# Storing the first expert pass in slot order, gathering it by token, and moving the second normalisation into the loop of spans

### What does this kernel compute?

```python
x = hidden_states                                   # (2, 2048, 128), float32
x = x + 0.5 * ffn(layernorm(x), Wr, br, W1, b1, W2, b2)     # first pass, 8 experts
x = x + attn(layernorm(x), Wq, Wk, Wv, Wb, Wdec, Wmix, ...)
x = x + 0.5 * ffn(layernorm(x), Wr, br, W1, b1, W2, b2)     # second pass

def ffn(x):   # top-1 routing, C = 4096 / 8 = 512 places for each expert
    probs = softmax(x @ Wr + br); idx = argmax(probs); gate = max(probs)
    # the first 511 tokens of an expert are kept, the others add nothing
    h = relu(expert_in @ W1[e] + b1[e]); eo = h @ W2[e] + b2[e]
    return eo brought back to the order of the tokens, times gate

def attn(hs): # 4 heads of 32, chunks of 32 tokens
    q, k, v = silu(causal_conv4(hs @ Wq.T)), ...k, ...v
    beta, gamma, mix = sigmoid(hs @ Wb.T), sigmoid(hs @ Wdec.T), sigmoid(hs @ Wmix.T + mix_bias)
    o_d = delta_rule_chunkwise(l2norm(q), l2norm(k), v, beta)   # a 32x32 triangular solve for each chunk
    ema = running average of v with decay gamma
    o = (1 - mix) * o_d + mix * ema
    return (rmsnorm(o) * onorm_w) @ Wo.T
```

### Which lines change?

The results of the first pass are stored by SyncE in slot order, one plain DMA for each expert (`eout_d`); after the last store GpSimd gathers them by token, 32 indirect DMAs of one tile each in the order of the spans, with a new index `gidx` (a dropped token reads a row of zeros). Loading the rows of expert 4 and later waits for `rows_used` and not for the scatter of an earlier expert. Residual, statistics and normalisation of the attention's input are done span by span: spans 0 and 1 ahead of the loop, spans 2 and 3 within it (`residual_stats`, `normalise`, `turn_pair`, `take_turned`); the square root and reciprocal become a rough reciprocal root on ScalarE and one Newton step on VectorE. In a span's projections the gates come first, ahead of q, k and v, and their spreading is split in three (`spread_beta`, `spread_decay`, `spread_mix`). ScalarE's and VectorE's loops over the spans are unrolled. The zeroing of `token_rows` is issued after the fills of the second pass's rows. Not in the cut diff: new semaphores, the waits renumbered for the gates' new place, and ScalarE's `take`, which follows the new order.

```diff
--- before.py
+++ after.py
...
+        gidx = sb("gidx", [P, NT], U32)
...
+        XN = TT[:, 3 * NT * D // 4:].rearrange("p (r t d) -> p r t d", r=2, t=TG)
...
                     fill_rows(1, 2 * CAP * e + CAP * h, e, sem("zeroed_second"))
+            for e in range(E):
+                sp.dma_start(back_v[:, SL * e:SL * e + SL, :], zero_row.unsqueeze(1).to_broadcast([P, SL, D])).then_inc(sem("back_zeroed"), 16)

             def ffn_io(k):
...
                 def load_rows(e):
-                    if e >= 4:
-                        sp.wait_ge(s["returned"][e % 4], 16 * SL * (k * E // 4 + e // 4))
+                    if e >= 4 and k:
+                        sp.wait_ge(s["returned"][e % 4], 16 * SL)
+                    if e >= 4 and not k:
...
+
+                def store_results(e):
+
+                    sp.wait_ge(s["eout_ready"], e + 1)
+                    sp.dma_start(eout_d[CAP * e:CAP * e + CAP, :].rearrange("(p s) d -> p (s d)", s=SL),
+                                 EO[e % 4].rearrange("p s d -> p (s d)")).then_inc(s["stored"][e % 4], 16)
+                if k == 0:
+                    for e in range(4, E):
+                        load_w1(e)
+                        load_rows(e)
+                        store_results(e - 4)
+                    for e in range(E - 4, E):
+                        store_results(e)
+                    return
                 for e in range(4, E):
                     load_w1(e)
...
                                      gate_d[s, 3 * H + h:3 * H + h + 1, b * 512:b * 512 + 512].broadcast_to([CH, 512])).then_inc(sem("left_in"), 16)

-            def spread_gates(s):
-
-                sp.wait_ge(sem("proj_taken"), NP * s + 8)
+            def spread_beta(s):
+
+                sp.wait_ge(sem("proj_taken"), NP * s + 2)
                 sp.dma_start(gate_d[s].rearrange("r (b l) -> r b l", b=B), EM[0:GR, :, s * 512:s * 512 + 512]).then_inc(sem("gates_stored"), 16)
                 sp.wait_ge(sem("gates_stored"), 16 * s + 16)
                 if s:
                     sp.wait_ge(sem("beta_turned"), s)
...
+
+            def spread_decay(s):
+
                 if s:
                     sp.wait_ge(sem("averaged"), s)
                 for n, dst in ((1, gb), (0, ga)):
                     for h in range(H):
                         sp.dma_start(dst[CH * h:CH * h + CH].rearrange("p b l -> p (b l)"),
                                      gate_d[s, H * n + h:H * n + h + 1, :].broadcast_to([CH, B * 512])).then_inc(sem(("ga_in", "gb_in")[n]), 16)
+
+            def spread_mix(s):
+
                 if s:
                     sp.wait_ge(sem("em_mixed"), s)
                 for h in range(H):
...
                 for s in range(SG):
+                    spread_beta(s)
+                    spread_decay(s)
                     if s:
                         spread_left(s - 1)
-                    spread_gates(s)
+                    spread_mix(s)
                 spread_left(SG - 1)
...
                 if k == 0:
-                    pool.wait_ge(sem("back_zeroed"), 16 * E)
+                    for r in range(4):
+                        pool.wait_ge(s["stored"][r], 16 * E // 4)
+                    pool.wait_ge(sem("rest_zeroed"), 16)
+                    for grp in turns:
+                        for t1 in range(grp * TG, grp * TG + TG):
+                            g.indirect_dma_start(QNT[:, place_of[1][t1], :], None, eout_d,
+                                                 bass.IndirectOffsetOnAxis(ap=gidx[:, t1:t1 + 1], axis=0)).then_inc(sem(f"gathered_{grp % (NG // B)}"), 16)
+                    return
+                pool.wait_ge(sem("back_zeroed"), 16 * E)
                 for e in range(E):
                     pool.wait_ge(s["eout_ready"], e + 1)
                     for c in range(SL):
...
                         tr(ps[n % 4][:, 0:P], wsc[n] if n < 3 * KT else woraw, ident[:, :]).then_inc(w_turned, 1)

-            def turn_group(s, g, r):
-
-                pe.wait_ge(s["xn_ready"], g * TG + TG)
-                if not (isinstance(g, int) and g < 2):
-                    pe.wait_ge(s["xnT_taken"], g - 1)
-                for k in range(TG):
-                    last = tr(ps[4 + 2 * r][:, P * k:P * k + P], XN[:, r, k, :], ident[:, :])
-                last.then_inc(s["xn_turned"], 1)
+            def turn_pair(s):
+
+                if not (isinstance(s, int) and s < 1):
+                    pe.wait_ge(sem("proj_taken"), s * NP)
+                for r in range(2):
+                    pe.wait_ge(sem("xn_ready_a"), s * 2 * TG + (r + 1) * TG)
+                    passed()
+                    for j in range(TG):
+                        last = tr(ps[r][:, P * j:P * j + P], XN[:, r, j, :], ident[:, :])
+                    last.then_inc(sem("xn_turned_a"), 1)
...
-            def project(s, first, part):
-                for n in part:
+            def project(s):
+                pe.wait_ge(sem("xnT_taken_a"), s * 2 + 2)
+                for n in range(NP):
                     kind, b = n // 2, n % 2
-                    if n >= 4 or not first:
+                    if n >= 4:
                         pe.wait_ge(sem("proj_taken"), NP * s + n - 3)
-                    if kind < 3:
-                        for j in range(KT):
-                            last = mm(ps[n % 4][:, :], cw[:, kind * KT + j, :], XNT[:, b, ds(s * 512 + j, 512)],
-                                      start=j == 0, stop=j == KT - 1)
-                    else:
+                    if kind == 0:
                         passed()
                         last = mm(ps[n % 4][0:GR, :], gw[:, :], XNT[:, b, ds(s * 512 + KT - 1, 512)],
                                   start=True, stop=True)
+                    else:
+                        for j in range(KT):
+                            last = mm(ps[n % 4][:, :], cw[:, (kind - 1) * KT + j, :], XNT[:, b, ds(s * 512 + j, 512)],
+                                      start=j == 0, stop=j == KT - 1)
                     last.then_inc(sem("proj_done"), 1)
...


-            s = {n: sem(f"{n}_a") for n in ("xn_ready", "xnT_taken", "xn_turned")}
-
-            for n in range(NG):
-                turn_group(s, n, n % 2)
-                if n == 1:
-                    pe.wait_ge(s["xnT_taken"], 2)
-                if 1 <= n < 7:
-                    project(0, True, [n - 1])
-            project(0, True, range(6, NP))
-            pe.wait_ge(s["xnT_taken"], NG)
+            turn_pair(0)
+            project(0)
+            turn_pair(1)
             gram(0, True)
             q_sums(0, True)
             with pe.Fori(0, SG - 1) as i:
-                project(i + 1, False, range(6))
+                project(i + 1)
                 join_first(i)
-                project(i + 1, False, range(6, NP))
                 join_second(i)
                 gram(i + 1, False)
+                turn_pair(i + 2)
                 q_sums(i + 1, False)
+
...
+                        act.wait_ge(sem("proj_taken"), s * NP + 4)
                         a(sqq, KQT[:, 1], ACT.Square).then_inc(sem("sqq_ready"), 1)
+                    if n == 7:
+                        square_k(s)
+
+            def root_variance(s):
+
+                act.wait_ge(sem("var_ready_a"), s + 1)
+                a(rstd[:, 8 * s:8 * s + 8], mv_pair[s % 2][:, :, 1], ACT.Abs_reciprocal_sqrt, bias=ceps[:, 0:1]).then_inc(sem("rstd_rough"), 1)
+
+            def take_turned(s):
+
+                for b in range(B):
+                    act.wait_ge(sem("xn_turned_a"), 2 * s + b + 1)
...
+            root_variance(1)
+            take_turned(0)
+            take(0)
             root_k(0)
+            take_turned(1)
             copy_gram(0, True)
             roots(0, True)
-            with act.Fori(1, SG) as i:
-                take(i, False, range(6))
-                square_k(i)
-                take_join(i - 1)
-                take(i, False, range(6, NP))
-                root_k(i)
-                copy_gram(i, False)
-                roots(i, False)
+            for i in range(SG - 1):
+                if i + 2 < SG:
+                    root_variance(i + 2)
+                take(i + 1)
+                take_join(i)
+                root_k(i + 1)
+                copy_gram(i + 1, False)
+                if i + 2 < SG:
+                    take_turned(i + 2)
+                roots(i + 1, False)
             take_join(SG - 1)
...
                     q = slice(Q * TQ, Q * TQ + TQ)
                     v.scalar_tensor_tensor(out=sidx[:, q], in0=target, scalar=float(E * CAP - 1), in1=over, op0=ALU.add,
                                            op1=ALU.max).then_inc(s["rows_ready"], 1)
+                    dve.wait_ge(s["rows_ready"], Q + 1)
+                    did(v.tensor_scalar(gidx[:, q], sidx[:, q], float(N), None, ALU.min))
...
                     if e >= 4:
-                        dve.wait_ge(s["returned"][e % 4], 16 * SL * (k * E // 4 + e // 4))
```

(188 more changed lines are left out.)

5 lines of the change are left out of this document (removed).

### What did one profiled run look like?

The page is one execution under the profiler, slowest core; times in us unless marked ns, Lnnn a source line. Parts: engine busy times, 40 slices in busy tenths (PEclk is TensorE's granted clock), DMA queues, the critical chain, the costliest instruction groups (busy, mean ns, idle before and its releaser), DMA issues. The chain is left out here.

```text
span 570.5 us, 19215 instructions
## 1 busy us (share of the span) xinstructions
PE 361.2 (63%) x8125; PEld 249.4 (44%) x8125; DVE 300.8 (53%) x1026; ACT 178.5 (31%) x310; POOL 181.6 (32%) x224
## 2 busy tenths in 40 slices
PE   5722266308959864985798595869998982046710
PEld 5711144204434443445443483558886772024400
DVE  7870133157648637643644375125788888323305
ACT  4522032103953232223223210225556444012200
POOL 5377257710122132112212401300000525707760
PEclk9999998557978967895697677699999996558765
DMA  8967323150030032004100400300000111123319
GB/s 252 297 225 214 99 60 117 52 161 1 0 95 26 1 84 78 1 2 108 54 0 15 138 9 30 88 4 2 1 0 1 39 33 38 52 89 96 95 49 291
DMA packets 44792, 42.74 MB, mean 75 GB/s; under 512 B 8972, under 2 KB 34080, under 8 KB 44736
## 3 DMA queue, kind: packets, MB, share of 16 engines
q1 hardware_dynamic: 40640, 33.46, 20.5%
q0 software_dynamic: 4096, 8.50, 4.6%
HBM read 22.48 MB, written 19.45 MB: 73 GB/s over the span
## 5 line engine op out<-in xcount | busy, mean ns | idle before, releaser
L484 POOL DMA_INDIRECT expert_rows<-X,KQ x64 | 62.2, 972 | 122.2 <-DVE KQ L1281 95.4
L680 PE MATMUL bank<-XNT,cw 128*128 (+1 forms) x192 | 90.9, 632 | 8.6 <-issue 7.9
L491 POOL DMA_INDIRECT token_rows<-W x64 | 61.3, 957 | 45.9 <-DVE W L1349 27.0
L680 PEld LDWEIGHTS bank<-XNT,cw 128*128 128x128 f32 x192 | 38.3, 202 | 57.1 <-issue 56.0
L640 PE MATMUL bank<-ident,W 128*128 128x128 f32 x64 | 13.6, 349 | 62.3 <-DVE W L1338 62.3
L1338 DVE TENSOR_SCALAR W<-W 128x128 f32<-128x128 f32 x64 | 18.1, 370 | 47.1 <-DMA W<-expert_rows 47.1
L640 PEld LDWEIGHTS bank<-ident,W 128*128 128x128 f32 x64 | 9.1, 176 | 76.1 <-issue 44.2
L702 PE MATMUL bank<-KQ 32*32 32x64 f32 x1024 | 28.7, 296 | 21.3 <-DVE VKA L1452 18.8
L702 PEld LDWEIGHTS bank<-KQ 32*32 32x32 f32 x1024 | 26.3, 159 | 23.7 <-issue 23.7
L821 PE MATMUL bank<-W 32*32 32x64 f32 x1024 | 27.8, 218 | 7.9 <-ACT W L1054 5.5
L1358 DVE SCALAR_TENSOR_TENSOR X<-XG,var,X 128x128 f32<-128x128 f32 x64 | 17.6, 346 | 25.5 <-DMA XG<-token_rows 25.5
(11 more groups left out here) (213 smaller groups left out, 806.9 us busy)
## 6 DMA issues: line engine op xcount, KB each, us to landing
expert_rows<-XG SPq DMA_DIRECT2D x21, 262.0 KB, 5.1
W<-expert_rows SPq DMA_DIRECT2D x16, 262.0 KB, 2.9
XG<-token_rows SPq DMA_DIRECT2D x16, 256.0 KB, 4.5
W<-gate_rows SPq DMA_DIRECT2D x32, 128.0 KB, 3.1
MX<-gate_rows SPq DMA_DIRECT2D x64, 64.0 KB, 2.2
X<-in_L_attn_hidden_states SPq DMA_DIRECT2D x4, 512.0 KB, 6.5
token_rows<-W SPq DMA_DIRECT2D x8, 256.0 KB
out_x<-X SPq DMA_DIRECT2D x8, 256.0 KB, 3.3
```

Of the source, the lines that this page charges most:

```text
L484: g.indirect_dma_start(slots_d[k], bass.IndirectOffsetOnAxis(ap=sidx[:, Q * TQ + n:Q * TQ + n + 1], axis=0), X[:, t1, :], None).then_inc(s ...
L491: g.indirect_dma_start(back_d, bass.IndirectOffsetOnAxis(ap=XE[e % 4][:, c, DI - 1:DI].bitcast(U32), axis=0), EO[e % 4][:, c, :], None).th ...
L680: last = mm(ps[n % 4][:, :], cw[:, kind * KT + j, :], XNT[:, b, ds(s * 512 + j, 512)], start=j == 0, stop=j == KT - 1)
```

### How fast was the old version?

| | before |
|---|---|
| time, median of 3 (lowest to highest) | 567.83 us (566.7 to 569.97) |
| profiled execution: time, span | 572.23 us, 570.5 us |
| TensorE matmul busy | 361.2 us (63%) |
| VectorE busy | 300.8 us (53%) |
| ScalarE busy | 178.5 us (31%) |
| GpSimd busy | 181.6 us (32%) |
| TensorE clock granted, 40 slices in tenths | 9999998557978967895697677699999996558765 |
| DMA busy, 40 slices in tenths | 8967323150030032004100400300000111123319 |

### Did it help?

Change in run time: +2.8%.

The changed kernel takes 584.63 us (583.16 to 587.22) beside 568.15 us (566.7 to 569.97) of the kernel before, both medians of 4: a ratio of 1.0277, 95% interval 1.0225 to 1.0328, about 16 us slower. The prediction was 563.0 us, between 552 and 573. The profiled execution has a span of 582.2 us where before had 570.5; that one of before took 572.23 us, 4 us over its median, so the profiles show 11.7 of the 16 us. Some launches of any kernel fall in a slower state, and the ratios compare fast launches alone, so they are not exactly the ratios of the medians given beside them.

What follows compares the result with a forecast made beforehand. It took GpSimd's scatters to bound the first pass's end and mostly TensorE the spans, with VectorE idling on beta. Terms -5 (first pass), -6 (early gates), +6 (turned groups) gave -5 us: 563.0 us, between 552 and 573.

Steps and rivals of the forecast that it cites:

- The experts run at 3.36 to 3.8 us and the first span's residual starts 5 to 6 us earlier: End of first pass: without scatters, experts at 3.36 to 3.8 us, last result near 100 us, residual at about 115 us.
- the 5 us I kept at the first Gram products: First span: of the residual's 5 to 6 us earlier start, 5 us remains at the first Gram product.
- VectorE refills the beta wait, TensorE's Gram gap shrinks by 1 to 4 us a span, 6 us in sum: Spans: early gates remove the beta wait; residual and normalisation of spans 2 and 3 refill most; gain about 6 us.
- Turned groups inside the loop cost 6 us: TensorE's chain: two to three added pairs, 2 x 1.11 us each at slow clock plus waiting, about 6 us.
- The strongest way to the other side: Second span's normalisation ahead of first Gram products: TensorE idles, clock halves, 3 us per span, about 574 us; slower: 0.24.
- the added side of the sum: Cost term of the forecast: about 6 us for turned groups inside TensorE's chain, off the path for the last one.

### Why was the prediction wrong?

The cause of the outcome: in the change ScalarE takes the rough root of the variance of the span after next ahead of the next span's projections, and that root waits for statistics that VectorE forms behind the solve. ScalarE stood 17.93 us, the four banks of PSUM that the projections use were full, and TensorE stood 12.21 and 9.84 us in the projections of spans 1 and 2. With that one call moved behind the projections the kernel took 558.60 us, 0.9855 of the kernel before (0.9756 to 0.9955), against 1.0277 with the change as made: it turns 16 us of loss into some 8 us of gain by ratio. "PSUM — Partial Sum Buffer" of the Trainium skill, section "Engine vs sequencer instructions", says that ScalarE's, VectorE's and GpSimd's queues are strict FIFO; the trace agrees, with the gates' sigmoids, whose products were done at 171.4 us, run at 189.86 us behind the root at 188.25.

Point by point:

- *The experts run at 3.36 to 3.8 us and the first span's residual starts 5 to 6 us earlier.* Right, and the gain a little too small: 3.36 us apart, and the residual at 112.96 us for 120.45, 7.5 us earlier. Of the 5 us I kept at the first Gram products, 4.2 us were there.
- *VectorE refills the beta wait, TensorE's Gram gap shrinks by 1 to 4 us a span, 6 us in sum.* Too small, and put down to the wrong part. In the kernel with that one call moved the three spans from Gram end to Gram end (the start of the last products of a span's Gram stage) take 49.1, 48.8 and 51.0 us where before took 49.7, 53.1 and 56.0, together 9.8 us less, with the turned groups already paid; TensorE's waits for VectorE in the Gram products, 5.73, 2.76 and 3.68 us before, are gone. But with the root ahead of the loop also moved, behind the first span's projections, and the gates put back behind q, k and v, between the joins, the kernel took 553.39 us, no more than with the gates first. There VectorE waits 2.08, 0.33 and 10.03 us for beta in spans 1 to 3 (before: 8.14, 8.48 and 9.02), and the Gram products wait for VectorE in none of them, so a long beta wait by itself doesn't cost TensorE. Several things differ from before in that kernel: VectorE has statistics and normalisation to do first (spans 1 and 2 only); SyncE sends the gates right after their sigmoid, where before they stood 2.9, 3.4 and 0.8 us in the queue; VectorE's step ahead of the masked products no longer meets a product of GpSimd, beside which a step took 2.30 us in span 1 and 2.20 in span 3 before, and 0.19 us in span 2 without one; `norm` stands ahead of `join`; and the loops of ScalarE and VectorE are unrolled. No kernel was run with any of these alone undone, so their shares of the time aren't measured.
- *Turned groups inside the loop cost 6 us.* Too large: 1.1 to 1.3 us a pair in the kernel with that one call moved, and TensorE waits for none of those in the loop, since VectorE has normalised them by then. For the pair ahead of the loop TensorE stands 6.06 us and works 2.16, but before it stood 6.63 us near the same place: from the last projection to the Gram end of span 0 the changed kernel takes 13.6 us, before 12.3.
- *The strongest way to the other side: idle time before the first Gram products, slow clock at the start of each span, 574 us.* Not what happened, though the time came out on that side: TensorE did stand 6.06 us before the second pair of turned groups, and the granted clock was 0.50 from 160 to 164 us, but 1.00 from 168 us on, and span 1's gates ran at full clock (1.90 us for four products, 3.57 us in span 0). The clock did fall to half and the products behind did start slow, but in the waits for the gates' sigmoids, which this rival doesn't have.
- *The step that failed* is the added side of the sum (6 us, all of it for turned groups). It priced what the moved work costs VectorE and TensorE and gave ScalarE's new program no term at all. The diff shows it: `root_variance(i + 2)` ahead of `take(i + 1)` on ScalarE, `residual_stats(i + 2)` behind `solve(i)` on VectorE. In the trace of before the solve ends about 15 us after span 1's projections begin (190 and 174.8 us), two groups of residual and statistics take 4.8 us, and with the gates first four banks are full after about 9 us (1.9 us of gates and 7.1 of q): 15 + 4.8 - 9 is 11 us, where 12.21 came. The wait and its size could have been had from the profile and the diff.
- The cost is more than the two waits, 22.05 us: the projections of spans 1 and 2 take 35.9 and 33.1 us where 20.87 us do without the wait, 27.2 us in all, since TensorE's clock falls to 0.50 in the wait and the products after it start slow. At the Gram end of span 3 the two kernels are 25.2 us apart.
- The same fault ahead of the loop, the root of span 1 before the copy of span 0's turned groups, made TensorE stand 6.61 us. With that one moved alone the kernel took 578.32 us (1.0184 of before), and span 0's Gram stage ended 5.2 us earlier; with both moved, 556.35 us (0.9803). The intervals of both ratios overlap those of the kernels without this move, so its worth rests on the profile.

That the order of two engines against each other did it, and not the amount of work in the loop, is shown from the other side too: with ScalarE's program left and VectorE's statistics ahead of the solve, the kernel took 567.17 us (0.9935).

### What carries over to other kernels?

When work is moved into a loop, write down each engine's program in its new order and ask of every wait what the engine has ready behind it; a 0.30 us operation cost 22 us of TensorE because it stood ahead of the operation that frees the banks. Put an operation for the span after next behind everything that the next span needs. A wait for a transfer can be in part a wait for the queue that issues it (2.9 of 8.14 us here): look at what SyncE issued just before. And a long wait on an engine isn't yet a price: the 10.03 us that VectorE stood for beta in the last span cost TensorE's Gram products none.

### What was not expected of the hardware?

Some operations of VectorE and of GpSimd slow each other where they meet. In the changed kernel the two scans of `average` take 3.15 us beside a copy of GpSimd that takes 1.93 us, here VectorE:

```profile
202.16 3.15 DVE L1497 TENSOR_TENSOR_SCAN EM<-W,carry 128x512 f32<-128x512 f32 x2
...
357.40 2.39 DVE L1497 TENSOR_TENSOR_SCAN EM<-W,carry 128x512 f32<-128x512 f32 x2
```

and GpSimd:

```profile
149.16 1.04 POOL L569 COPY VKA<-W 128x1024 f32<-128x1024 f32 x1 [5.99 <-DVE W L1454]
...
202.30 1.93 POOL L569 COPY VKA<-W 128x1024 f32<-128x1024 f32 x1 [6.79 <-DVE W L1454]
```

Apart from each other the same scans take 2.39 us (at 357.40) and the same copy 1.04 us (at 149.16). In the changed kernel it is off the path in span 1: behind the scans VectorE waits 2.35 us for ScalarE. In the kernel before it was on the path: the step that took 2.30 us beside GpSimd's product, and 0.19 us without it, stood just ahead of the masked products for which TensorE's Gram products of span 1 waited 5.73 us. How much of that wait it made was not tested by a run.
